# Denominators of layer four in every second tile: ScalarE weights the blocks and GpSimd sums them, in place of column-tiled matmuls

### Which function is being tuned?

```python
XW = mobius_matvec(W, X)
sq = jnp.sum(XW * XW, axis=-1, keepdims=True)
gamma = 2.0 / jnp.maximum(1.0 - sq, EPS)
nominator = A_hat @ (gamma * XW)                 # 4096x4096 times 4096x128
denominator = _clamp_abs(A_hat @ (gamma - 1.0))  # 4096x4096 times 4096x1
two_mean = nominator / denominator
m = mobius_scalar_mul(0.5, two_mean)
AXW = mobius_scalar_mul(A_hat.sum(-1, keepdims=True), m)
return expmap0(jax.nn.relu(logmap0(AXW)))
```

### What was edited?

In the odd tiles of layer four (1, 3, 5, 7 of each group) TensorE has no denominator matmuls any more. ScalarE instead multiplies each of the four blocks by its column of q into one of four buffers, and GpSimd adds the 16 weighted blocks of a group up, 15 additions, into `pool_den`. At the end of the group TensorE adds the sum over the partitions of `pool_den` to that of `den_s`, with four more matmuls of one column. The buffers are those of layer one's gates. A slot that held an odd tile is released by TensorE and by ScalarE. GpSimd's work for the tail of the last group is interleaved with the sums.

```diff
...
         h_t = sb("h_t", [P, C])
+        SUMS = BLOCKS // 2 - 1
+        scaled = [r_t, z_t, n_t, msg_t]
+        pool_den = pre_t
         y_nat = sb("y_nat", [P, B, D])
...
         avg32 = sb("avg32", [P, 1])
+        ones = sb("ones", [P, 1])
         mhalf = sb("mhalf", [P, BLOCKS])
...
         norm_ready, scale_ready = sem("norm_ready"), sem("scale_ready")
+        tile_used, scaled_ready, den_summed = sem("tile_used"), sem("scaled_ready"), sem("den_summed")
         acc_done, acc_free, den_free = sem("acc_done"), sem("acc_free"), sem("den_free")
...
                     elif q == L3:
-                        sp.wait_ge(den_mm, GROUPS * TILES + done)
+                        sp.wait_ge(tile_used, 2 * done)
+                        if k % 2:
+                            sp.wait_ge(scaled_ready, 2 * done)
                     elif q == L1:
...
                     for b in range(B):
-                        last = nc.tensor.matmul(e1[:, b:b + 1], den_s[:, b * P:(b + 1) * P], avg32[:, :], start=True, stop=True)
+                        nc.tensor.matmul(e1[:, b:b + 1], den_s[:, b * P:(b + 1) * P], avg32[:, :], start=True, stop=False)
+                        if b == 0:
+                            pe.wait_ge(den_summed, (e + 1) * SUMS)
+                        last = nc.tensor.matmul(e1[:, b:b + 1], pool_den[:, b * P:(b + 1) * P], ones[:, :], start=False, stop=True)
                     last.then_inc(den_nat, 1)
...
                         mm = nc.tensor.matmul(acc[:, :], src_hi[:, jb, :], lo, start=False, stop=closes and q == 3)
-                    mm.then_inc(tile_done, 1)
-                    if p == L3:
+                    if p == L2:
+                        mm.then_inc(tile_done, 1)
+                    elif k % 2:
+                        mm.then_inc(tile_used, 2)
+                    else:
                         if k == 0:
...
                             last = nc.tensor.matmul(den_ps[32 * q:32 * q + 32, :], q_all[:, j:j + 1].to_broadcast([P, 32]),
-                                                    ring[:, k % SLOTS, q, :], start=k == 0, stop=k == TILES - 1)
-                        last.then_inc(den_mm, 1)
+                                                    ring[:, k % SLOTS, q, :], start=k == 0, stop=k == TILES - 2)
+                        last.then_inc(tile_used, 2)
...
                 if k == 1:
-                    act.wait_ge(den_mm, GROUPS * TILES + (e + 1) * TILES)
+                    act.wait_ge(tile_used, 2 * TILES * (e + 1))
                     nc.scalar.activation(den_s[:, :], den_ps[:, :], ACT.Copy).then_inc(den_free, 1)
...
+            def scale_tile(g, first, k):
+                if first:
+                    act.wait_ge(q_ready, k + 1)
+                for q in range(B):
+                    i = k // 2 * B + q
+                    if i >= B:
+                        act.wait_ge(den_summed, g * SUMS + max(i - B, 1))
+                    elif not first:
+                        act.wait_ge(den_summed, g * SUMS + i - B + 1)
+                    nc.scalar.activation(scaled[q][:, :], ring[:, k % SLOTS, q, :], ACT.Copy,
+                                         scale=q_all[:, k * B + q:k * B + q + 1]).then_inc(scaled_ready, 1)
...
                     nc.scalar.activation(split_slot(t_hi2, t_hi, k), ring[:, k % SLOTS, 2:B, :], ACT.Copy).then_inc(split_hi, 1)
+                    if p == L3 and k % 2 and k < TILES - 1:
+                        scale_tile(g, first, k)
                     if p == L2 and k == 0:
...
                     source_hi(p, TILES - 1)
+                if p == L3:
+                    scale_tile(g, first, TILES - 1)
...
             def first_half(p, g):
-                dve.wait_ge(tile_done, ((AGG[p] - 1) * GROUPS + g) * TILES + TILES // 2)
+                if p == L2:
+                    dve.wait_ge(tile_done, g * TILES + TILES // 2)
+                else:
+                    dve.wait_ge(tile_used, 2 * (g * TILES + TILES // 2))
                 nc.vector.tensor_copy(half_t[:, :], acc_a[:, :]).then_inc(half_free, 1)
             def last_half(p, e):
-                n = (AGG[p] - 1) * GROUPS + e + 1
-                dve.wait_ge(tile_done, n * TILES)
-                dve.wait_ge(half_free, n)
+                if p == L2:
+                    dve.wait_ge(tile_done, (e + 1) * TILES)
+                else:
+                    dve.wait_ge(tile_used, 2 * TILES * (e + 1))
+                dve.wait_ge(half_free, (AGG[p] - 1) * GROUPS + e + 1)
                 nc.vector.tensor_tensor(agg_t[:, :], acc_b[:, :], half_t[:, :], ALU.add).then_inc(acc_free, 1)
...
             g_.memset(avg32[:, :], 1.0 / 32)
+            g_.memset(ones[:, :], 1.0)
             g_.memset(halves, 0.5)
...
-            def tail2(e, chain):
+            def tail2_roots(e):
                 pool.wait_ge(mx_ready, e + 1)
...
+            def tail2_scale(e, chain):
                 pool.wait_ge(scale_ready, e + 1)
...
-            def tail3(e, chain):
+            def sum_tile(g, first, k):
+                for q in range(B):
+                    i = k // 2 * B + q
+                    if i == 0:
+                        continue
+                    pool.wait_ge(scaled_ready, g * (BLOCKS // 2) + i + 1)
+                    if i == 1:
+                        if not first:
+                            pool.wait_ge(den_nat, g)
+                        g_.tensor_tensor(pool_den[:, :], scaled[0][:, :], scaled[1][:, :], ALU.add).then_inc(den_summed, 1)
+                    else:
+                        pool.wait_ge(den_summed, g * SUMS + i - 1)
+                        g_.tensor_tensor(pool_den[:, :], pool_den[:, :], scaled[q][:, :], ALU.add).then_inc(den_summed, 1)
+            def tail3(e):
                 pool.wait_ge(v_ready, e + 1)
-
-            def looped(tail, count=GROUPS - 1):
-                with pool.Fori(0, count) as e:
-                    tail(e, chain)
...
                 tail2_norm(e, chain)
-                tail2(e, chain)
+                tail2_roots(e)
+                tail2_scale(e, chain)
             for k in range(3):
...
                 split(L3, k, chain)
-            tail2(last, chain)
+            sum_tile(0, True, 1)
+            sum_tile(0, True, 3)
+            tail2_roots(last)
+            sum_tile(0, True, 5)
+            tail2_scale(last, chain)
             split(L3, last, chain)
-            looped(tail3)
-            tail3(last, chain)
+            sum_tile(0, True, 7)
+            with pool.Fori(1, GROUPS) as g:
+                sum_tile(g, False, 1)
+                tail3(g - 1)
+                for k in (3, 5, 7):
+                    sum_tile(g, False, k)
+            tail3(last)
...
```

### What did one profiled run look like?

The page is one execution under the profiler, slowest core; times in us unless marked ns, Lnnn a source line. Parts: engine busy times, 40 slices in busy tenths (PEclk is TensorE's granted clock), DMA queues, the critical chain, the costliest instruction groups (busy, mean ns, idle before and its releaser), DMA issues. The chain is left out here.

```text
span 1296.4 us, 19478 instructions
## 1 busy us (share of the span) xinstructions
PE 1207.9 (93%) x5388; PEld 693.8 (54%) x5388; DVE 860.3 (66%) x1706; ACT 687.6 (53%) x1589; POOL 399.9 (31%) x372
## 2 busy tenths in 40 slices
PE   5799999999998899999999889999999999999995
PEld 4677777777777333333333346666665544444442
DVE  6756656656656989999999945666666444444442
ACT  3576666666667546565564134555555534444442
POOL 4644435444434222333233872111123100000000
PEclk8899999999999999999999999999999999999998
DMA  9699999999999557666676558888877677766761
GB/s 336 232 317 347 345 342 348 349 339 339 344 344 348 184 171 232 204 197 194 209 226 198 191 173 294 295 294 297 296 283 273 226 256 245 236 240 236 251 236 47
DMA packets 115531, 340.74 MB, mean 263 GB/s; under 512 B 7728, under 2 KB 17200, under 8 KB 99120
## 3 DMA queue, kind: packets, MB, share of 16 engines
q1 hardware_dynamic: 108672, 337.67, 75.9%
q10 hardware_dynamic: 6832, 2.76, 0.8%
HBM read 271.19 MB, written 69.21 MB: 263 GB/s over the span
## 5 line engine op out<-in xcount | busy, mean ns | idle before, releaser
L1026 DVE TENSOR_TENSOR t_lo<-t_ps,t_hi 128x512 fp32r<-128x512 f32 x256 | 172.0, 687 | 147.0 <-ACT t_hi L715 146.7
L446 PE MATMUL acc_ps<-att_p,nat_a 128*128 128x512 f32 x512 | 241.3, 607 | 25.5 <-POOL att_p L1161 16.0
L981 DVE TENSOR_TENSOR t_lo<-ring,t_hi 128x1024 fp32r<-128x1024 f32 x128 | 161.9, 1266 | 132.3 <-ACT t_hi L652 127.0
L1136 POOL TENSOR_TENSOR t_out<-t_hi,t_lo 128x512 f32<-128x512 f32 x128 | 167.1, 1308 | 194.7 <-DVE t_lo L1026 187.5
L652 ACT ACTIVATE t_hi<-ring 128x1024 fp32r<-128x1024 f32 x128 | 135.0, 1055 | 135.8 <-DMA ring<-kept 135.8
L446 PEld LDWEIGHTS acc_ps<-att_p,nat_a 128*128 128x128 f32 x512 | 90.5, 189 | 170.0 <-issue 126.8
L715 ACT ACTIVATE t_hi<-t_ps 128x512 fp32r<-128x512 f32 x256 | 149.3, 605 | 35.8 <-PE t_ps L483 33.6
L483 PE MATMUL t_ps<-ident,ring 128*128 128x128 f32 x1024 | 156.8, 278 | 8.5 <-DMA ring<-in_adj_dram 8.5
L483 PEld LDWEIGHTS t_ps<-ident,ring 128*128 128x128 f32 x1024 | 130.6, 143 | 42.7 <-issue 9.4
L1017 DVE SCALAR_TENSOR_TENSOR att_w<-t_ps,exp_ms,ring 128x512 f32<-128x512 f32 x224 | 153.1, 740 | 0.0
L1161 POOL TENSOR_TENSOR att_p<-att_w,ring 128x512 f32<-128x512 f32 x64 | 85.4, 1334 | 206.9 <-DVE att_w L1017 196.0
(11 more groups left out here) (169 smaller groups left out, 1551.6 us busy)
## 6 DMA issues: line engine op xcount, KB each, us to landing
ring<-in_adj_dram SPq DMA_DIRECT2D x128, 1024.0 KB, 6.0
ring<-kept SPq DMA_DIRECT2D x128, 1024.0 KB, 4.8
kept<-t_out SPq DMA_DIRECT2D x128, 512.0 KB, 8.0
x_all<-in_x_dram SPq DMA_DIRECT2D x8, 256.0 KB, 9.0
out_dram<-x_new ACTq DMA_DIRECT2D x8, 256.0 KB, 5.5
w_nat<-in_L_gnn_W_ih_dram ACTq DMA_DIRECT2D x1, 192.0 KB, 5.7
w_nat<-in_L_gnn_W_hh_dram ACTq DMA_DIRECT2D x1, 192.0 KB, 6.6
w_nat<-in_L_gnn_W_msg_dram ACTq DMA_DIRECT2D x1, 64.0 KB, 2.8
```

Of the source, the lines that this page charges most:

```text
L446: nc.tensor.matmul(acc_ps[:, :], nat_a[:, jb, :], att_p[:, jb % PBUFS, :], start=jb == 0, stop=jb == BLOCKS - 1).then_inc(att_mm, 1)
L981: nc.vector.tensor_tensor(split_slot(t_lo2, t_lo, k), ring[:, k % SLOTS, 2:B, :], split_slot(t_hi2, t_hi, k).bitcast(F32), ALU.subtract).t ...
L1026: nc.vector.tensor_tensor(t_lo[:, jb % LAG, :], t_ps[jb % LAG][:, :], t_hi[:, jb % LAG, :].bitcast(F32), ALU.subtract).then_inc(lo_ready, 1)
L1136: g_.tensor_tensor(t_out[:, k % 2, jb % B, :], t_hi[:, jb % LAG, :].bitcast(F32), t_lo[:, jb % LAG, :].bitcast(F32), ALU.add).then_inc(hal ...
```

### What were the times without the change?

| | |
|---|---|
| median of 3 runs | 1298.16 us (1297.28 to 1299.05) |
| profiled execution, its own time | 1298.2 us |
| span of its profile | 1296.4 us |
| granted TensorE clock, mean | 0.989 |
| busy in the span | PE 1207.9, DVE 860.3, ACT 687.6, POOL 399.9 us |
| busy in 1140 to 1180 us (layer four) | PE 40.00, DVE 18.51, ACT 18.92, POOL 1.64 us; granted clock 1.00; DMA share 0.67, 235 GB/s |
| from the start of one group of layer four to the next, in the chain of waits | 35.65 us (1109.62, 1145.28, 1180.93, 1216.58) |
| source of the last group written for layer four (POOL, nat_a) | 1022.49 us, for 1.04 us |
| a tile of the ring, from issue to landing | 4.8 us, median |

### What was expected?

TensorE was taken to bound layer four: 38 us saved on odd tiles, less 8 for added matmuls and 3 for the first group, is 27; less 2 of boundary loss, 1298 - 25 = 1273 us, range 1265 to 1284.

### What happened to the run time?

Run time went up by 1.6%.

The changed kernel takes 1318.66 us, median of 4 runs (1317.66 to 1321.5), against 1298.61 us for the kernel before, run beside it (1297.28 to 1299.66). The ratio is 1.0162, with a 95% interval of 1.0148 to 1.0176: the kernel is 20 us slower. The profiled execution has a span of 1315.9 us, at a mean granted clock of 0.973.

The account below looks back on a forecast made before the run.

Parts of the forecast that it names:

- TensorE bounds layer four: Layer four: TensorE busy in all 40 of 40 us; 32 odd tiles fall from 4.30 to 3.10 us, 38 us saved.
- The added one-column matmuls give 8 us back: Layer four, TensorE: four more one-column matmuls per group; the present four cost 7.7 us in eight groups, so 8 us returns.
- The first group gains 2 to 4 us less than the others: Layer four's first group: its last tile's source is written only at 1023.5 us, off TensorE; 3 us in the sum.
- 2 us of loss at the group boundaries and at the end: Layer four's group boundaries and the end: 2 us lost, as TensorE must now also wait for GpSimd's last addition.
- The moved work fits: Per group of about 32 us: ScalarE gets some 10 us beside its 17, GpSimd 15 additions of 1.31 us, 20 us.
- The strongest way to be slower: Layer four: 2.4 us additions make ScalarE wait, splits come late, TensorE starves; group 37 us, kernel about 1310; slower 0.05.

### Why was the prediction wrong?

The forecast was 1273 us, between 1265 and 1284; the kernel took 1318.66.

**The main cause.** GpSimd's additions and VectorE's operations hold each other up. While a 128x512 addition of about 1.3 us runs, a 4-column operation of VectorE that begins beside it lasts until it ends, up to 1.30 us in place of 0.16. VectorE's part of the splits stands behind a chain of such operations, and TensorE waits for it. With the additions cut to 16 of 512 columns, and all else as in the changed kernel, the time is 1272.63 us; so their width costs 46 us. With the same additions put beside the kernel before, whose matmuls are all kept and where nothing waits for a sum, the time is 1323.62 us against 1298.26: 25 us of pure disturbance.

Each step of the prediction, in turn:

- *TensorE bounds layer four, so each odd tile falls from 4.30 to 3.10 us, 38 us in all.* The size was right: an odd and an even tile together take 7.40 us where TensorE doesn't wait. But TensorE did not stay the limit. In groups 2 to 8 it waits 23.1 us for splits that VectorE delivers late, up to 3.1 us at a time, and after such a gap the granted clock was 0.58 for the next 3 us. Its own work took 14.9 us longer there than with the narrow additions (237.4 against 222.5 us for the same matmuls, at a granted clock of 0.95 against 1.00).
- *The added one-column matmuls give 8 us back.* Right: with the narrow additions a group takes 31.79 us, and 35.65 us before less four times 1.20 is 30.85, which leaves 0.94 us per group, or 7.5 us in eight.
- *The first group gains 2 to 4 us less than the others, as the source of its last tile comes from a chain that doesn't run on TensorE.* The reason was right, the size too small. With the narrow additions the group took 37.3 us, 1.6 us more than before, instead of the 3.9 us less of the others, and TensorE waited 2.2 us for that source. In the changed kernel it took 45.8 us, 10.1 more. The chain from the square roots to the last source, 9.94 us before (1012.55 to 1022.49), was 14.08 us (1017.03 to 1031.11), its first small operations held to 1.2 us each. It also began 4.5 us later, though layer four had begun 1.8 us earlier, and TensorE stood 6.6 us for a split meanwhile.
- *2 us of loss at the group boundaries and at the end, where TensorE must wait for GpSimd's last addition.* This was too much: TensorE waited 0.3 us for a sum from 1040 to 1300 us, and the end from the last `agg_t` on took 17.4 us in both kernels. That the narrow additions gave 1272.63 us, nearly the 1273 us forecast, is in part luck: this term too large and the one before it too small cancel.
- *The moved work fits, as ScalarE and GpSimd have the time.* This is the step that failed. By busy time it did fit: taking most of ScalarE's added load away gained nothing (its passes on 16 of 512 columns: 1320.18 us), GpSimd was busy in 138 of 220 us, and an addition on its own still took about 1.3 us. The step asked whether the helpers would be ready in time, and put what GpSimd's work does to VectorE at nothing. That is where the 46 us went.
- *The strongest way to be slower: additions of about 2.4 us beside VectorE, so that sums and slots come late.* It had the right pair of engines and the wrong victim. The additions had means of 1.3 to 1.7 us, and TensorE waited 0.3 us for a sum. The harm was on the other side: 23 small operations from the norms to tanh in every group, most of them waiting for the one before. From the first of them to the subtraction behind them the timeline of the changed kernel shows 14.4 us (1160.28 to 1174.72), against 6.1 us with the narrow additions:

```profile
1104.63 0.17 DVE L863 TENSOR_TENSOR sc<-sc 128x4 f32<-128x4 f32 x1
...
1110.72 1.23 DVE L1016 TENSOR_TENSOR t_lo<-ring,t_hi 128x1024 fp32r<-128x1024 f32 x1
```

Leaving 20 of the 23 out took 35 us off the changed kernel and 4 us off the one before.

**What could have warned.** The trace of the kernel before shows the disturbance in layer two, where VectorE multiplies two tensors of 128x1536 that both lie in SBUF, the on-chip working memory. That takes 1.75 us at the median. Here it began inside a GpSimd product:

```profile
718.59 1.27 POOL L1161 TENSOR_TENSOR att_p<-att_w,ring 128x512 f32<-128x512 f32 x1 [0.23 <-DVE att_w L1017]
719.15 2.32 DVE L1045 TENSOR_TENSOR att_p<-att_w,ring 128x1536 f32<-128x1536 f32 x1
```

It ended 1.61 us behind the end of GpSimd's product, about as if it had started only then. In layer four of the changed kernel VectorE's TENSOR_TENSOR, SCALAR_TENSOR_TENSOR and TENSOR_SCALAR on SBUF operands ended with the additions. The Trainium skill, in "SBUF — State Buffer", section "Who interferes with whom", says that VectorE and GpSimd share one pair of ports under an exclusive lock: a VectorE instruction with two inputs in SBUF, or in a two-port mode as `tensor_scalar` can be, blocks against a GpSimd instruction that reads SBUF, and the later one waits for the whole of the other. The traces agree.

The row that misled me fits too. In layer one GpSimd's additions of 1.31 us ran beside this subtraction of VectorE, one of whose inputs is in PSUM, the memory that matmuls write to:

```profile
L1026 DVE TENSOR_TENSOR t_lo<-t_ps,t_hi 128x512 fp32r<-128x512 f32 x256 | 172.0, 687 | 147.0 <-ACT t_hi L715 146.7
```

None of these took more than 0.69 us, so the row showed no price to either engine.

**It goes both ways.** Where the large subtraction (1.21 us) began with or before an addition, it was the addition that lasted 2.36 us, as here in the changed kernel's timeline:

```profile
1178.99 2.36 POOL L1173 TENSOR_TENSOR pre_t<-pre_t,r_t 128x512 f32<-128x512 f32 x1 [5.42 <-ACT r_t L658]
1178.99 1.21 DVE L1016 TENSOR_TENSOR t_lo<-ring,t_hi 128x1024 fp32r<-128x1024 f32 x1
```

**What stays open.** In the first group the chain of the last source began 25.2 us behind layer four's first matmul, against 18.9 before and 21.1 with the narrow additions, and ran 14.1 us against 9.9 and 10.0. So the width of the additions accounts for most of both. Where the 2.2 us of later start with the narrow additions come from was not tested.

### What carries over to other kernels?

Before work goes to an idle GpSimd, list what VectorE does at the same time: a chain of short dependent operations on SBUF was the costly neighbour here, since each link can cost a whole GpSimd instruction, eight times its own length in this kernel. Count links times the duration of the GpSimd instruction, not busy shares, and see which queue has something urgent behind that chain. A price taken from a stretch where VectorE read from PSUM does not hold for one where it reads SBUF alone.

### What did the runs show of the hardware?

- 128x4 operations of VectorE, 0.16 us alone, lasted up to 1.30 us beside 128x512 additions of GpSimd of 1.26 to 1.39 us, and ended with them to within a few hundredths of a microsecond. A GpSimd addition on 16 columns took 0.22 us where nothing held it up, and the means of VectorE's operations beside such additions stayed at 161 to 179 ns.
- An addition beside a 1.21 us subtraction of VectorE, both inputs in SBUF, was recorded at up to 2.36 us, as against 1.27 us by itself.
- ScalarE's pass over 128x512 with a scale per partition is recorded at 0.71 us, but four in a row start 0.62 us apart (1150.92, 1151.54, 1152.15, 1152.76).
- After 3.1 us without a matmul TensorE's granted clock was 0.58 over the next 3 us and 0.85 over the 3 us behind them. Over groups 2 to 8, with 23.4 us idle in all, it was 0.95 against 1.00 with 0.04 us idle, and the same matmuls kept TensorE busy for 14.9 us more.
